# Graph-attention kernel: rows gathered once per unit in the four narrow edge passes, destination table made by TensorE, edge products in the third pass

## The chip, the cores and the metric

The kernel runs on one core of a Trainium2 chip. The metric is the device time of one execution in microseconds (us). The engines are named as the profile names them: PE is TensorE (PEld its weight loads), DVE is VectorE, ACT is ScalarE, POOL is GpSimd and SP is SyncE, which here only issues DMAs.

## The reference

Four graph blocks stand one behind the other, each behind a layer norm and a ReLU and with a residual. There are 3125 nodes of 256 features and 50,000 edges, sorted by their destination.

```python
x = x + gat_ln_elu(relu(ln(x)))        # layer 0: 8 heads of 32
x = x + gat2(elu(gat1(relu(ln(x)))))   # layers 1, 2: 8 heads of 64, then 1 of 256
x = x + attention_with_edge_term(...)  # layer 3: 1 of 256, logits + edge_attr @ w_e (64 values)
x = x + gat4(prelu(gat3(...)))         # layers 4, 5 with self loops: 4 of 128, then 1 of 256

# every layer
e     = leaky_relu(el[src] + er[dst] (+ edge term))
m     = segment_max(e, dst)
ex    = exp(e - m[dst]);  denom = segment_sum(ex, dst)
out   = segment_sum(ex / denom[dst] * h[src], dst)
```

## The kernel before

**Stages.** `prepare` builds index tables from the edge lists. Then node phases 0 to 6 and edge passes 0 to 5 alternate. Node phase n finishes the layer before, normalises, projects 25 blocks of 128 nodes on PE and writes a table of rows in DRAM: the projected features and the source logit of each head (`row` = 264, 520, 257, 257, 516, 257 values). Edge pass n gathers rows of that table by the edges' source, weighs them and sums them per destination.

**Tiling of an edge pass.** 128 edges are a tile, two tiles a unit, four units a group. There are 196 units, but a unit whose edges lie in more than one block of destinations is visited once for each, so a pass walks over 220 units: 55 groups, 440 tiles. The accumulator has `CW` columns for each block: 264, 520, 257, 257, 520 and 258. Passes 0, 2, 3 and 5 are narrow; passes 1 and 4 are wide (two matmuls a tile, `CW > 512`).

**One slot of the pipeline.** A slot works on three groups at once. For group g+1 and g, POOL has gathered rows (L993, one indirect DMA for each tile, 440 a pass) into a ring of four group buffers `e_rows`; before it writes over a unit it waits for `summed`, the matmuls that read it. DVE finds segment maxima of the logits (L1033, L1035, L1037), links tiles (L1046, L1049), bounds them (L1057 to L1062), makes the exponents (L1069 to L1082) and, last, `drop` (L1086). In passes 0, 1, 3 and 4 it then copies (or, in pass 3, adds the edge term to) the source logits of the next group: `source_logits`, L1016 to L1021, one instruction that waits for the rows of that group. In passes 2 and 5 PE reads the logits from the gathered rows itself. PE turns them (L1177), and with that the next slot's L1033 can start. For group g-1 the messages are rows times weight: ACT (L1296) and, in passes 0, 1 and 4, DVE (L1095) write them over the gathered rows. For group g-2 PE sums messages with a one-hot matrix (L1217, `sums(0)` to `sums(3)`, 16 or 32 matmuls) and DVE adds the sums to the accumulator (L1115), after it has rescaled it (L1105, L1107; the factor comes from PE L1198 and ACT L1276).

**Order in a slot.** Each engine works in the order of the code, which repeats for every group. On PE: sums(0), L1232, sums(1), L1238 and L1241, sums(2), L1247 and L1248, destination logits of the next group (L1187, 8 matmuls with `e_onehot_T`), L1198, sums(3), L1177. `e_onehot_T` is copied for each group by ACT (L1264) out of `onehot_nodes`, a table of bytes that stays in SBUF. `blocks_of` (L960) loads four block numbers into registers with a TENSOR_LOAD.

**Node phase 0 and prepare.** Node phase 0 also makes the one-hot tables, two groups beside each node block: bytes for `e_onehot` on DVE (L770), sent to DRAM by ACT (L840), and `onehot_nodes` on DVE (L774) from a row of destinations that a DMA spreads over all partitions (L513). `prepare` computes the edge term in four chunks: product L296 and sum L298 of 128x6272 values on DVE, stored, gathered in the order of the walk and turned by PE.

## Time and profile before

| | us |
|---|---|
| median of three runs | 4329.18 |
| lowest and highest of them | 4327.34, 4339.91 |
| profiled execution, its own time | 4343.25 |
| its span in the profile | 4341.5 |
| busy PE / DVE / ACT / POOL | 3484.2 / 2829.3 / 2534.0 / 2629.4 |
| mean granted clock of PE | 0.815 of full speed |

The profile is of one execution. Busy times are those of instructions; the issue of an indirect DMA counts as busy time of POOL, the landing of its rows doesn't. The granted clock has two levels, 1.0 (2.4 GHz) and 0.5 (1.2 GHz); a mean between them tells how the time was divided.

### The profile page before, as it was taken

What the parts mean: (1) busy time and instruction counts of PE and PEld (TensorE: products, weight loads), DVE (VectorE), ACT (ScalarE), POOL (GpSimd) and SP (SyncE); (2) the same over time, 40 slices, a digit from 0 to 9 for tenths busy, and PEclk for the clock granted to TensorE, in tenths of its full rate; (3) what the DMA queues carried; (4) which work ended last, traced back from release to release, by engine and by line L of the source; (5) the groups of instructions that cost most, each with busy time, mean ns of one, the idle gap of its engine ahead of it and who ended that gap; (6) DMA issues with size and microseconds to landing.
All of it is one profiled execution on the core that took longest, in us unless ns stands there. A gap on an engine that the chain in (4) does not pass through costs nothing. (4 is left out here: it accounts for less than half of the span.)

```text
span 4341.5 us, 78141 instructions
## 1 busy us (share of the span) xinstructions
PE 3484.2 (80%) x15162; PEld 2494.2 (57%) x15163; DVE 2829.3 (65%) x9332; ACT 2534.0 (58%) x7613; POOL 2629.4 (61%) x2900
## 2 busy tenths in 40 slices
PE   0458989668999986889876989865999995689994
PEld 0236666436777765666654666643777774456663
DVE  7867777777888874444444455566778788454445
ACT  0147777438999974555534555533788872355552
POOL 0267777347777715777735777734777760577772
PEclk9977777778999996776787677777999998677766
DMA  4754444347777723444455444446777763444444
GB/s 169 218 149 127 128 128 128 90 148 223 218 218 218 219 81 105 120 119 120 120 134 145 118 120 119 119 118 198 223 221 221 220 193 84 107 120 120 119 119 130
DMA packets 330843, 650.25 MB, mean 150 GB/s; under 512 B 70969, under 2 KB 199322, under 8 KB 330202
## 3 DMA queue, kind: packets, MB, share of 16 engines
q0 software_dynamic: 155168, 467.51, 39.2%
q1 hardware_dynamic: 165344, 172.72, 13.4%
q10 hardware_dynamic: 10202, 8.69, 0.6%
q14 instruction: 96, 0.79, 0.1%
q8 instruction: 33, 0.54, 0.1%
HBM read 590.86 MB, written 57.78 MB: 149 GB/s over the span
## 5 line engine op out<-in xcount | busy, mean ns | idle before, releaser
L993 POOL DMA_INDIRECT e_rows<-dram_rows_table,src_of x2640 | 2499.0, 947 | 1158.4 <-issue 721.3
L1217 PE MATMUL e_ps_sum<-e_rows,e_onehot 128*128 128x260 f32 (+3 forms) x7040 | 2290.1, 468 | 44.2 <-DVE acc L1115 34.4
L1217 PEld LDWEIGHTS e_ps_sum<-e_rows,e_onehot 128*128 128x128 f32 x7040 | 1473.1, 226 | 326.5 <-issue 66.6
L1296 ACT ACTIVATE e_rows<-e_rows 128x64 f32<-128x64 f32 (+3 forms) x5500 | 1611.2, 378 | 0.2
L1264 ACT ACTIVATE e_onehot_T<-onehot_nodes 128x1024 bf16 (+1 forms) x330 | 348.0, 1054 | 1018.3 <-PE e_ps_logits L1187 965.7
L1115 DVE TENSOR_TENSOR acc<-acc,e_ps_sum 128x520 f32 (+3 forms) x1320 | 672.2, 509 | 268.4 <-PE e_ps_sum L1217 127.0
L1033 DVE TENSOR_TENSOR_SCAN e_ps_logits<-e_pens,e_ps_logits 8x128 f32<-8x128 bf16 (+2 forms) x330 | 138.0, 418 | 442.0 <-PE e_ps_logits L1177 439.7
L1303 ACT ACTIVATE e_onehot<-e_bytes_in 128x1024 f32<-128x1024 uint8 x330 | 345.4, 1047 | 44.3 <-PE e_ps_sum L1217 44.3
L1095 DVE TENSOR_TENSOR e_rows<-e_rows,e_ps_weights 128x512 f32<-128x512 f32 (+1 forms) x660 | 343.6, 556 | 0.0
L872 PE MATMUL n_ps_proj<-n_wx,n_hT 128*128 128x258 f32 (+5 forms) x1100 | 329.8, 445 | 0.0
L859 PE MATMUL n_ps_hT<-ident,n_h 128*128 128x128 f32 x400 | 85.2, 320 | 277.5 <-DVE n_h L562 210.2
L787 POOL TENSOR_TENSOR n_small<-n_small,eps 128x1 f32<-128x1 f32 x125 | 35.0, 280 | 390.8 <-DVE n_small L556 286.5
L821 ACT ACTIVATE n_hT<-n_ps_hT 128x256 f32<-128x256 f32 (+1 forms) x150 | 67.8, 452 | 346.4 <-PE n_ps_hT L859 345.6
L872 PEld LDWEIGHTS n_ps_proj<-n_wx,n_hT 128*128 128x128 f32 x1100 | 215.5, 216 | 80.9 <-issue 61.2
L1238 PEld LDWEIGHTS e_ps_chain<-e_links,spread 1*128 1x128 f32 (+2 forms) x660 | 108.6, 205 | 247.2 <-DVE e_links L1049 222.5
L859 PEld LDWEIGHTS n_ps_hT<-ident,n_h 128*128 128x128 f32 x400 | 48.0, 156 | 322.7 <-DVE n_h L562 209.0
L1238 PE MATMUL e_ps_chain<-e_links,spread 1*128 1x16 f32 (+2 forms) x660 | 141.5, 288 | 110.7 <-DVE e_links L1049 110.6
L1105 DVE TENSOR_TENSOR acc<-acc,e_ps_rho 128x256 f32 (+1 forms) x330 | 168.4, 510 | 80.9 <-DVE acc L1115 64.7
L1232 PEld LDWEIGHTS e_ps_chain<-e_ends,pick 8*128 8x128 f32 (+2 forms) x660 | 117.8, 222 | 176.3 <-DVE e_ends L1037 111.2
L1187 PE MATMUL e_ps_logits<-e_er_parts,e_onehot_T 128*128 x2640 | 160.2, 173 | 71.7 <-DVEq L1011 44.4
L1247 PEld LDWEIGHTS e_ps_chain<-ident,e_links 1*128 1x128 f32 (+2 forms) x660 | 117.9, 222 | 163.6 <-issue 82.3
L1187 PEld LDWEIGHTS e_ps_logits<-e_er_parts,e_onehot_T 128*128 128x128 bf16 x2640 | 122.7, 100 | 103.8 <-issue 85.2
(162 smaller groups left out, 3429.7 us busy)
## 6 DMA issues: line engine op xcount, KB each, us to landing
e_rows<-dram_rows_table,src_of POOLq DMA_INDIRECT x2640
e_bytes_in<-dram_onehot SPq DMA_DIRECT2D x330, 128.0 KB
e_pens<-dram_pen SPq DMA_DIRECT2D x1265, 8.0 KB
n_dst_bcast<-dram_dst_local SPq DMA_DIRECT2D x55, 256.0 KB, 3.9
ea_in<-in_edge_attr SPq DMA_DIRECT2D x4, 3136.0 KB, 10.9
dram_rows_table<-n_tb SPq DMA_DIRECT2D x75, 128.5 KB, 2.8
dram_x_mid<-n_x_out SPq DMA_DIRECT2D x75, 128.0 KB, 2.3
n_in_x<-dram_x_mid SPq DMA_DIRECT2D x75, 128.0 KB, 2.6
```

The lines of the kernel that those rows point to most:

```text
L872: mm = nc.tensor.matmul(psum_f[t.b % 2][:, at:at + hi - lo], hT[:, t.b, k * P:(k + 1) * P], wx[:, k, lo:hi], start=(k == 0), stop=(k == L. ...
L993: nc.gpsimd.indirect_dma_start(out=rows[r][:, s, 0:L.row], out_offset=None, in_=io[f"rows{n}"][:, :], in_offset=bass.IndirectOffsetOnAxis( ...
L1033: v.tensor_tensor_scan(ps_el, pens[0:R8, p, 0, :], ps_el, LOW, ALU.add, ALU.max)
L1095: v.tensor_tensor(per_head(R[:, s, 0:F], H), per_head(R[:, s, 0:F], H), ps_weights[:, s:R8:GROUP].unsqueeze(2).to_broadcast([P, H, D]), AL ...
L1105: v.tensor_tensor(per_head(A[:, 0:F], H), per_head(A[:, 0:F], H), rho.unsqueeze(2).to_broadcast([P, H, D]), ALU.mult)
L1115: v.tensor_tensor(A, A, S, ALU.add).then_inc(st["added"].sem, 1)
L1187: mm = nc.tensor.matmul(ps_er[:, s, :, :].rearrange("p h c -> p (h c)"), onehot_T[:, s, :], er_parts[:, bass.ds(blocks[s // UNIT] * H, H), ...
L1217: mm = nc.tensor.matmul(ps_sum[k % sum_bufs][:, 512 * h:512 * h + HALF], onehot[:, q, s, :], rows[r][:, s, HALF * h:HALF * (h + 1)], start ...
L1238: nc.tensor.matmul(ps_links_all, sb["spread"][0:H, :], links[0:H, 0:20].rearrange("p (d s) -> p d s", d=2)[:, :, 0:GROUP], start=True, sto ...
L1264: nc.scalar.activation(onehot_T[:, :, :].rearrange("p s e -> p (s e)"), sb["onehot_T"][:, bass.ds(g * GE, GE)], ACT.Copy).then_inc(st["tur ...
L1296: m = nc.scalar.activation(R[:, s, h * D:(h + 1) * D], R[:, s, h * D:(h + 1) * D], ACT.Copy, scale=R[:, s, F + h:F + h + 1])
L1303: nc.scalar.activation(onehot[:, q, :, :].rearrange("p s d -> p (s d)"), bytes_in[:, q, :], ACT.Copy).then_inc(st["onehot"].sem, 1)
```

## The change

**Gathers.** In narrow passes (`by_unit`) POOL gathers each of the 196 units once, 392 gathers in place of 440, into a ring of 40 units, `e_units`. Messages go from there to four buffers `e_parts`, so they are no longer written in place. POOL waits for the messages of the group that read a unit 40 back, and, before it gathers unit k, for the landing of unit k-2, which it then counts in `landed`. Which places of the ring a group reads is known from two small tables, `unit_at` and `unit_need`, made in `prepare`: DVE and ACT load four places into registers (`units_of`), DVE loads one more number and waits for `landed` to reach it (`units_needed`). All narrow passes have `source_logits` now, in four copies (one for each unit) in place of one or none.

**Destination table.** `onehot_nodes` leaves SBUF. In node phase 0 PE spreads a row of destinations with a matmul of one row of ones (L927); ACT turns the even groups into the table (two Abs, one Relu), DVE the odd ones (two comparisons); ACT sends both to DRAM. In every pass SP loads 256 KB for each group into two buffers, and ACT's copy (L1264) is gone.

**Edge products.** They leave `prepare`. In the third pass (pass 2) DVE multiplies and sums the 512 values per partition of a group between the links and the bounds. In node phase 3 they are stored, gathered with two indirect DMAs of POOL, turned by PE and copied by DVE.

```diff
@@ edge_pass, DVE: source logits
-                dve.wait_ge(*st[f"rows{r}"].at(16 * GROUP * (c.turn(ahead) + 1)))
-                if L.edge_term:
-                    v.tensor_tensor(el[:, p, :], rows[r][:, :, F], sb["edge_term"][:, bass.ds(g * GROUP, GROUP)],
-                                    ALU.add).then_inc(st["el"].sem, 1)
-                else:
+                if not by_unit:
+                    dve.wait_ge(*st[f"rows{r}"].at(16 * GROUP * (c.turn(ahead) + 1)))
                     v.tensor_copy(by_tile(el[:, p, 0:R8]), rows[r][:, :, F:F + H]).then_inc(st["el"].sem, 1)
+                    return
+
+                from_units = units_of(mybir.EngineType.DVE, g)
+                dve.wait_ge(*st["landed"].at(units_needed(v, g)))
+                for k, unit in enumerate(from_units):
+                    tiles = slice(k * UNIT, (k + 1) * UNIT)
+                    if L.edge_term:
+                        m = v.tensor_tensor(el[:, p, tiles], unit[:, :, F],
+                                            sb["edge_term"][:, bass.ds(g * GROUP + k * UNIT, UNIT)], ALU.add)
+                    else:
+                        m = v.tensor_copy(by_tile(el[:, p, 0:R8])[:, tiles, :], unit[:, :, F:F + H])
+                m.then_inc(st["el"].sem, 1)
@@ edge_pass, POOL
+            if by_unit:
+                for k in range(UNITS):
+
+                    free = k - UNIT_RING + BLOCKS - 1
+                    if free >= 0:
+                        pool.wait_ge(*st["message_act"].at(len(act_steps) * (free // GROUP_UNITS + 1)))
+                        if dve_steps:
+                            pool.wait_ge(*st["message"].at(len(dve_steps) * (free // GROUP_UNITS + 1)))
+                    pool.sem_inc(st["gathering"].sem, 1)
+                    if k >= AHEAD:
+                        landed(k - AHEAD)
+                    for j in range(UNIT):
+                        at = (k % UNIT_RING) * UROW + j * L.row
+                        gather(units[:, at:at + L.row], sb["src_by_tile"][:, UNIT * k + j:UNIT * k + j + 1],
+                               st[f"rows{k % ring}"].sem)
@@ edge_pass, DVE: messages
-                R = rows[r]
+                R = parts_of(c, 1)
+                if by_unit and dve_steps:
+                    from_units = units_of(mybir.EngineType.DVE, u)
@@ edge_pass, ACT
-                if c.within(2):
-                    turned(g + 2)
@@ edge_pass, SP
+                sp.wait_ge(*st["er_ps"].at(g - 1))
+                sp.dma_start(onehot_T[:, p, :, :].rearrange("p s e -> p (s e)"),
+                             io["onehot_T"][bass.ds(g * P, P), :]).then_inc(st[f"turned{p}"].sem, 16)
@@ edge_pass, DVE: edge products of pass 2
+                v.tensor_tensor(view, view, ps_att.unsqueeze(1).to_broadcast([P, GROUP, EDGE_DIM]), ALU.mult)
+                v.drain()
+                v.tensor_reduce(sb["edge_term"][:, bass.ds(c.no * GROUP, GROUP)], view, AX_X, ALU.add).then_inc(
+                    st["ea_used"].sem, 1)
@@ prepare, DVE
-            for n in range(NCH):
-                w = min(CH, EPP - n * CH)
-                dve.wait_ge(s_eain[n % 2], 16 * (n // 2 + 1))
-                view = ea_in[:, n % 2, 0:w * EDGE_DIM].rearrange("p (j d) -> p j d", d=EDGE_DIM)
-                v.tensor_tensor(view, view, att_e[:, :].unsqueeze(1).to_broadcast([P, w, EDGE_DIM]), ALU.mult)
-                v.drain()
-                v.tensor_reduce(ea_out[:, n * CH:n * CH + w], view, AX_X, ALU.add).then_inc(s_eadone, 1)
@@ node phase 0, DVE: odd groups
-                    v.tensor_scalar(sb["onehot_T"][:, bass.ds(g * GE, GE)], dst_bcast[:, p, :], sb["lane"][:, 0:1],
-                                    None, ALU.is_equal).then_inc(st["oh_used"].sem, 1)
+                    for half in range(2):
+                        dve.wait_ge(*st["oh_spread"].at(2 * g + half + 1))
+                        v.tensor_scalar(of_nodes[:, b4, half * 512:(half + 1) * 512], ps_dst[half][:, :],
+                                        sb["lane"][:, 0:1], None, ALU.is_equal).then_inc(st["oh_used1"].sem, 1)
@@ node phase 0, ACT: even groups
+                        for half in range(2):
+                            act.wait_ge(*st["oh_spread"].at(2 * g + half + 1))
+                            nc.scalar.activation(apart[:, half, :], ps_dst[half][:, :], ACT.Abs,
+                                                 bias=minus_lane[:, 0:1]).then_inc(st["oh_used0"].sem, 1)
+                        nc.scalar.drain()
+                        nc.scalar.activation(of_nodes[:, b4, :], apart[:, :, :].rearrange("p h e -> p (h e)"),
+                                             ACT.Relu, scale=-1.0, bias=1.0).then_inc(st["oh_made"].sem, 1)
```

Pass 0, DVE, from the last exponent to the first scan of the next slot, before (`e_rows` are gathered rows, `rows1` counts what has landed in the second group buffer, `el_ps` PE's turned logits):

```order
L1082 TENSOR_TENSOR e_diff<-e_logit 128x64 [waits weights_ps]
L1086 TENSOR_TENSOR e_drop<-e_logit 1x8 [waits rho_ps]
L1016 ISA
L1021 COPY e_el<-e_rows 128x8x8 [waits rows1]
L1032 REGISTER_ALU [waits pens1]
L1033 SCALAR_TENSOR_TENSOR e_ps_logits<-e_pens,e_ps_logits 64x128 [waits el_ps]
```

The same place with the change:

```order
L1232 TENSOR_TENSOR e_drop<-e_logit 1x8 [waits rho_ps]
L1046 ISA
L1046 TENSOR_LOAD unit_at
L1053 ISA
L1053 TENSOR_LOAD unit_need
L1053 ISA x2
L1167 ISA [waits landed]
L1167 COPY e_el<-e_units 128x2x8
L1167 ISA
L1167 COPY e_el<-e_units 128x2x8
...
L1179 REGISTER_ALU [waits pens1]
L1180 SCALAR_TENSOR_TENSOR e_ps_logits<-e_pens,e_ps_logits 64x128 [waits el_ps]
```

Two register loads and four copies stand where one copy stood. The same sequence stands in passes 2, 3 and 5; in passes 2 and 5 nothing stood between `drop` and L1033.

Pass 2, DVE, from the links to the bounds, before:

```order
L1049 SCALAR_TENSOR_TENSOR e_links<-chain_pen,e_links,e_ps_chain 1x9
L1057 TENSOR_REDUCE e_bound<-e_ps_chain 8x2 [waits links_ps]
L1059 SCALAR_TENSOR_TENSOR e_seg<-e_pens,e_bound,e_seg 8x128
L1062 SCALAR_TENSOR_TENSOR e_top<-e_pens,e_bound,e_seg 8x128
```

With the change:

```order
L1196 SCALAR_TENSOR_TENSOR e_links<-chain_pen,e_links,e_ps_chain 1x9
L1135 TENSOR_TENSOR e_ea_in<-e_ea_in,e_ps_weights 128x512 [waits ea_in0]
L1137 ISA
L1137 TENSOR_REDUCE edge_term<-e_ea_in 128x8
L1204 TENSOR_REDUCE e_bound<-e_ps_chain 8x2 [waits links_ps]
```

The products stand between the links and the bounds that PE needs for the top.

Node phase 0, PE, one block of nodes in the loop, before (`n_hT` is the turned block, `n_ps_proj` its projection):

```order
L857 REGISTER_ALU [waits hT_sb]
L859 MATMUL n_ps_hT<-ident,n_h 128x128 [waits pre_done]
L859 MATMUL n_ps_hT<-ident,n_h 128x128
L867 REGISTER_ALU
L868 REGISTER_ALU [waits table_sb]
L872 MATMUL n_ps_proj<-n_wx,n_hT 128x272 [waits hT_sb]
L872 MATMUL n_ps_proj<-n_wx,n_hT 128x272
```

The same with the change, from the projection on:

```order
L916 MATMUL n_ps_proj<-n_wx,n_hT 128x272 [waits hT_sb]
L916 MATMUL n_ps_proj<-n_wx,n_hT 128x272
L922 ISA
L925 ISA [waits oh_in0]
L927 MATMUL ps_dst<-n_dst_row,n_one_row 128x512 [waits oh_used1]
L925 REGISTER_ALU
L927 MATMUL ps_dst<-n_dst_row,n_one_row 128x512 [waits oh_used1]
L925 ISA [waits oh_in1]
L927 MATMUL ps_dst<-n_dst_row,n_one_row 128x512 [waits oh_used0]
L925 REGISTER_ALU
L927 MATMUL ps_dst<-n_dst_row,n_one_row 128x512 [waits oh_used0]
L903 MATMUL n_ps_hT<-ident,n_h 128x128 [waits pre_done,hT_sb]
```

Four matmuls into the same two PSUM banks follow each projection; `oh_used1` is DVE's reading of them, `oh_used0` ACT's. The next block's L903 stands behind them.

## Rows read from the trace of the kernel before

**Rows 1.** The page, busy time, share of the span and instructions of each engine.

```profile
PE 3484.2 (80%) x15162; PEld 2494.2 (57%) x15163; DVE 2829.3 (65%) x9332; ACT 2534.0 (58%) x7613; POOL 2629.4 (61%) x2900
```

**Rows 2.** Windows by stage: stretch and length, busy us (instructions), PE's clock, DMA share, GB/s.

```profile
0.00:89.60 89.60, 5.44 (x22) 4.51 (x23) 67.69 (x63) 0.00 (x0) 6.57 (x10) 1.00 0.46 176
89.60:244.70 155.10, 62.34 (x150) 37.48 (x150) 127.76 (x193) 19.90 (x77) 34.38 (x50) 0.98 0.67 207
244.70:820.50 575.80, 496.59 (x1980) 345.57 (x1980) 403.39 (x1497) 414.83 (x1595) 416.90 (x440) 0.73 0.46 122
...
961.50:1579.50 618.00, 570.51 (x2860) 431.83 (x2860) 515.89 (x1442) 555.92 (x2035) 416.38 (x440) 0.97 0.73 207
...
1652.40:2225.30 572.90, 491.48 (x1980) 341.59 (x1980) 276.55 (x1166) 303.55 (x660) 416.22 (x440) 0.71 0.43 115
...
2310.10:2883.80 573.70, 493.04 (x1980) 340.63 (x1980) 284.84 (x1221) 303.47 (x660) 416.69 (x440) 0.71 0.43 115
...
3714.90:4289.40 574.50, 498.00 (x1980) 344.95 (x1980) 280.79 (x1221) 303.52 (x660) 416.38 (x440) 0.70 0.42 114
```

**Rows 3.** The gathers of line L993 in pass 0, idle before them, who waited.

```profile
L993 POOL DMA_INDIRECT e_rows<-dram_rows_table,src_of x440: 942/946/1045, 245.5 to 795.2; - x147
...
  PE e_ps_sum L1217: 17.4, 57
...
  DVE e_el L1021: 25.4, 26
```

**Rows 4.** Timeline of POOL in pass 0: one gather: start, duration, idle before.

```profile
559.75 0.95 POOL L993 DMA_INDIRECT e_rows<-dram_rows_table,src_of  x1 [0.30 <-issue]
```

**Rows 5.** The gathers of L993 in pass 3: who waited.

```profile
  DVE e_el L1018: 79.3, 51
```

**Rows 6.** Windows of single slots: pass 0 at low and high clock, pass 2 likewise.

```profile
568.93:580.47 11.54, 11.54 (x37) 8.06 (x38) 7.32 (x27) 6.64 (x27) 8.80 (x10) 0.50 0.48 128
590.70:599.25 8.55, 7.77 (x37) 5.12 (x37) 7.00 (x27) 6.38 (x25) 6.42 (x8) 0.90 0.46 127
1905.13:1916.60 11.47, 11.30 (x37) 8.10 (x38) 4.92 (x21) 5.07 (x13) 8.73 (x10) 0.50 0.44 119
1966.59:1975.10 8.51, 7.44 (x37) 4.94 (x37) 4.83 (x21) 5.05 (x12) 6.38 (x8) 0.92 0.47 120
```

**Rows 7.** Register loads of line L960 on DVE: ns minimum, median, maximum.

```profile
L960 DVEq TENSOR_LOAD <-block_of x654: 336/343/600, 279.6 to 4285.1; - x164
```

**Rows 8.** Timeline of DVE in pass 0, end of a slot at nearly full clock.

```profile
598.48 0.15 DVE L1086 TENSOR_TENSOR e_drop<-e_logit 1x8 f32<-1x8 f32 x1
598.57 0.21 DVE L1021 COPY e_el<-e_rows 128x64 f32<-128x64 f32 x1
```

**Rows 9.** Timeline in pass 2, end of a slot at nearly full clock.

```profile
1973.49 0.14 DVE L1086 TENSOR_TENSOR e_drop<-e_logit 1x1 f32<-1x1 f32 x1
...
1973.55 1.14 PE L1217 MATMUL e_ps_sum<-e_rows,e_onehot 128*128 128x257 f32 x4
...
1974.79 0.28 PE L1177 MATMUL e_ps_logits<-ident,e_rows 128*8 128x128 f32 x1
```

**Rows 10.** Timeline of DVE in prepare: the first edge product and the step behind the last.

```profile
17.49 6.69 DVE L296 TENSOR_TENSOR ea_in<-ea_in,att_e 128x6272 f32<-128x6272 f32 x1 [4.47 <-DMA ea_in<-in_edge_attr]
...
70.93 0.42 DVE L301 CAST src_f<-src_rows 128x512 f32<-128x512 int32 x1
```

**Rows 11.** Timeline in node phase 0: one block of nodes and the next one's norm.

```profile
182.78 0.41 DVE L562 TENSOR_SCALAR n_h<-n_in_x,n_small 128x256 f32<-128x256 f32 x1
...
183.25 0.69 PE L859 MATMUL n_ps_hT<-ident,n_h 128*128 128x128 f32 x2 [2.24 <-DVE n_h L562]
...
183.73 2.02 PE L872 MATMUL n_ps_proj<-n_wx,n_hT 128*128 128x272 f32 x4
...
184.27 0.75 DVE L774 TENSOR_SCALAR onehot_nodes<-n_dst_bcast,lane 128x1024 bf16 x1
...
188.35 0.41 DVE L562 TENSOR_SCALAR n_h<-n_in_x,n_small 128x256 f32<-128x256 f32 x1 [0.22 <-issue]
```

More of the change, by code:

```diff
@@ L230, in _ @@
             act.dma_start(sb["block_of"][0:1, :], io["walk_block"][0:WALK].unsqueeze(0)).then_inc(s_bi, 16)
+            act.wait_ge(s_t, 3)
+            with nc.allow_non_contiguous_dma(reason="one number per unit"):
+                for name, numbers in (("walk_unit_at", at_i), ("walk_unit_need", need_i)):
+                    act.dma_start(io[name].rearrange("(k p) -> p k", p=P), numbers[:, :]).then_inc(s_b, 16)
+            act.wait_ge(s_b, 48)
+            for name in ("unit_at", "unit_need"):
+                act.dma_start(sb[name][0:1, :], io["walk_" + name][0:WALK].unsqueeze(0)).then_inc(s_bi, 16)
             act.wait_ge(s_g[1], 16 * WALK_ROWS)
@@ L355, in _ @@
         def _(pe):
-            pe.wait_ge(s_in, 128)
-            for n, rows in enumerate((src_f, dst_f, ends, starts, ea_rows)):
+            pe.wait_ge(s_in, 144)
+            for n, rows in enumerate((src_f, dst_f, ends, starts)):
                 if n == 0:
@@ L392, in __init__ @@
         self.turn = first // NODE_RING + i
+        self.half = first // 2 + NODE_RING // 2 * i
     @property
@@ L781, in _ @@
             def _(pool):
+                if n == EDGE_TERM_PASS + 1:
+                    pool.wait_ge(*st["ea_store"].at(16))
+                    for k in range(WALK_ROWS):
+                        nc.gpsimd.indirect_dma_start(
+                            out=ea_rows[:, k, :], out_offset=None, in_=io["ea_units"][:, :],
+                            in_offset=bass.IndirectOffsetOnAxis(ap=sb["unit_i"][:, k:k + 1], axis=0)).then_inc(
+                                st["ea_got"].sem, 16)
                 def slot(behind):
@@ L914, in tmp @@
             return c.enter_context(nc.sbuf_tensor(f"e{n}_{name}", shape, dt))
-        rows = [tmp(f"rows{r}", [P, GROUP, CW]) for r in range(ring)]
+        if by_unit:
+            units = tmp("units", [P, UNIT_RING * UROW])
+            parts = tmp("parts", [P, ring, GROUP, CW])
+            last_maxima = tmp("last_maxima", [P, 2, R8])
+        else:
+            rows = [tmp(f"rows{r}", [P, GROUP, CW]) for r in range(ring)]
         bytes_in = tmp("bytes_in", [P, 2, GE], U8)
         onehot = tmp("onehot", [P, 2, GROUP, P])
-        onehot_T = tmp("onehot_T", [P, GROUP, P], BF16)
+        onehot_T = tmp("onehot_T", [P, 2, GROUP, P], BF16)
         er_parts = tmp("er_parts", [P, BLOCKS * H, 3], BF16)
@@ L963, in blocks_of, with parts_of, units_of, units_needed @@
             return got
+        def parts_of(c, back):
+            return parts[:, (c.r - back) % ring, :, :] if by_unit else rows[(c.r - back) % ring]
+        def units_of(kind, g):
+            _, got = nc.values_load_multi_w_load_instructions(
+                sb["unit_at"][0:1, bass.ds(g * GROUP_UNITS, GROUP_UNITS)], engines=(kind,), min_val=0,
+                max_val=UNIT_RING - 1, skip_runtime_bounds_check_because="a unit's place is a remainder")
+            return [units[:, bass.ds(place * UROW, UROW)].rearrange("p (j c) -> p j c", c=L.row) for place in got]
+        def units_needed(eng, g):
+            return eng.value_load(sb["unit_need"][0:1, bass.ds(g * GROUP_UNITS + GROUP_UNITS - 1, 1)], min_val=1,
+                                  max_val=UNITS)
         @blk.sync
@@ new lines, in landed @@
+            def landed(k):
+                pool.wait_ge(*st[f"rows{k % ring}"].at(16 * UNIT * (k // ring + 1)))
+                pool.sem_inc(st["landed"].sem, 1)
+            if by_unit:
+                for k in range(UNITS):
[7 more added lines that the diff above has]
+                        landed(k - AHEAD)
+                    for j in range(UNIT):
+                        at = (k % UNIT_RING) * UROW + j * L.row
+                        gather(units[:, at:at + L.row], sb["src_by_tile"][:, UNIT * k + j:UNIT * k + j + 1],
+                               st[f"rows{k % ring}"].sem)
+                for k in range(UNITS - AHEAD, UNITS):
+                    landed(k)
+            else:
+                for g in range(GROUPS):
+                    for s in range(GROUP):
+                        if s % UNIT == 0:
+                            if g >= ring:
+                                pool.wait_ge(*st["summed"].at(GROUP_UNITS * (g - ring) + s // UNIT + 1))
+                            pool.sem_inc(st["gathering"].sem, 1)
+                        step = g * GROUP + s
+                        gather(rows[g % ring][:, s, 0:L.row], sb["src_of"][:, step:step + 1],
+                               st[f"rows{g % ring}"].sem)
@@ L1145, in slot @@
                     tile_chain(c)
+                if c.within(0) and n == EDGE_TERM_PASS:
+                    edge_products(c)
                 if at_work:
-                    messages(u, r, 0, 4)
+                    messages(u, c, 0, 4)
                 if c.within(0):
@@ L1152, in slot @@
                 if at_work:
[L1153 removed]
+                    messages(u, c, 4, 8)
                 if summing:
```

286 lines of the change are left out of this document (175 added, 111 removed).

## Prediction

> **What bounds the kernel now.** I read the page's busy shares first [rows 1], then the windows by stage [rows 2], the gathers of one pass and who waits for them [rows 3 to 5], single slots at either clock [rows 6], and the few instructions between two slots [rows 8, 9]. The page names no engine: PE is busy 80% of the span, the others about 60%. The stages tell more. The four narrow passes take 575.8, 572.9, 573.7 and 574.5 us although DVE has 403 us of work in the first and 277 to 285 in the others. What they share is POOL. A gather takes 0.95 us and 0.30 of issue, 1.25 together [rows 4]; 440 of them are 550 us, which is the stretch from the first (245.5) to the last (795.2), and some 25 us for the last group are the rest of the pass. POOL waited for a free buffer only 17.4 us [rows 3]. So a narrow pass goes at 10.0 us a group, eight gathers, and the source logits of pass 3 wait for rows 79.3 us [rows 5].
>
> But PE is just behind. Its granted clock in narrow passes is 0.70 to 0.73, so it had the high level 40 to 46% of the time. A slot in pass 0 takes 11.54 us at the low level, with PE busy throughout, and 8.55 at nearly the high one; in pass 2 it is 11.47 and 8.51 [rows 6]. With 46% of the time at high level pass 0 makes a group in 1/(0.46/8.55 + 0.54/11.54) = 9.94 us, POOL's pace: low-clock slots are slower than the gathers and let them run ahead, high-clock slots use that up. What the change gives depends on the slots at either level, and on the clock.
>
> **Gathers, the gain.** 392 gathers by 1.25 us are 490 us, 8.9 us a group in place of 10.0. That is 60 us a pass, if nothing else were late. At the low clock PE alone needs 11.5 us, so those slots gain nothing. Only high-clock slots could.
>
> **Gathers, the price on DVE.** Behind `drop` DVE now loads the places, loads the need, waits for `landed` and makes four copies, each with a register step; PE's turn (L1177) and the next slot's first scan wait for the last of them. A register load takes 0.34 us [rows 7]; two are 0.7, and I add 0.5 for the dispatch and register steps around them and 0.4 for the three further copies (0.09 apart as those of [rows 8], with a step each), both estimates. Today the copy starts 0.09 us behind the start of `drop` and lasts 0.21 [rows 8]. So `el` comes about 1.4 us later (bounds: 0.5, if the loads are overlapped with the exponents, and 2.0). In pass 0 DVE's own chain ends the high-clock slot (7.00 busy of 8.55 in order, copy last), so it grows by 1.5, and by 0.25 for the loads ahead of the messages: 10.3 us. At the low level PE ends the slot, I add 0.2: 11.7. With the same share of high clock: 1/(0.46/10.3 + 0.54/11.7) = 11.0 us a group, 1.0 over now, +55 us; with shares from 0.7 to 0.2 it is +37 to +75. Some of the loads will lie in waits: I take **+45**.
>
> The Trainium skill, DMA: Bandwidth & Descriptors, section "Latency and other measured facts", puts a `tensor_load` at about 600 ns at least. Here the median is 0.34 us [rows 7] and the measurement decides; by the page pass 0 would grow by another 0.5 us a high-clock group, some 13 us in all.
>
> In passes 2, 3 and 5 the copies are hidden in part: at high clock PE has sums(3), 1.14 us, from 1973.55 to 1974.69 and turns the logits at 1974.79, while `drop` starts at 1973.49 [rows 9]. `el` ready at 1973.49 + 1.9 = 1975.4 is 0.6 to 0.7 us behind that. So high-clock slots become 9.2 us, low-clock ones 11.3 as now (sums(3) is about twice as long there). At the present 0.41 of high clock: 1/(0.41/9.2 + 0.59/11.3) = 10.33, +18 us a pass; at 0.6 it is 9.9, at 0.8 9.55, -25. Since the waits for rows go (79 us in pass 3 [rows 5]), the high share may rise somewhat. I take **-8 each for passes 3 and 5**, bounds -45 and +18.
>
> **Edge products.** Per group of pass 2, 512 values by two instructions: L296 takes 6.69 us for 6272 [rows 10], that is 0.55 each, with a drain about 1.3. They stand ahead of the bounds, for which PE waits. In a high-clock slot DVE has 4.83 us of work in 8.51 [rows 6], so part of it falls in a gap, and I count 0.5 there and 0.1 at the low level. Pass 2: 9.7 and 11.4, at 0.42 10.6, +33; at 0.8 zero. **+15**, bounds -20 and +40.
>
> **New waits.** POOL waits for the landing of unit k-2, and its next gathers are queued behind that; the two gathers of unit k-1 between them take 2.5 us, and I cost the wait at nothing. If a landing took longer, each 0.1 us would be 20 us a pass (196 units). SP waits for the last destination logits ahead of the new 256 KB load; the pens and bytes queued behind it wait for later events of the same slot anyway. 0.
>
> **prepare.** DVE's first product starts at 17.49 and the next step at 70.93 [rows 10]: 53.4 us go. The casts behind them then wait for the index gathers and for two trips of ACT's DMAs to DRAM that the products cover today. **-44**, bounds -35 and -53. New table steps are small and lie in the same wait.
>
> **Node phase 0.** One block now takes 5.1 to 5.6 us (L562 at 182.78 and 188.35 [rows 11]), and 127.76 of the stage's 155.1 are DVE [rows 2]. DVE's two L774 at 0.75 become two comparisons of 512 from PSUM for one group, less work. But there is a chain now: L859 0.69, L872 2.02, two spreads of 512 columns (0.5 each at most, as L872's four matmuls of 272), ACT's Abs, a spread for the odd group, and DVE's two comparisons (for these 0.6 each, from L562's 0.41 for 256 values), and only behind those, in DVE's order, the next norm; PE's next L859 is behind the odd spreads as well. From the end of L562 at 183.19 that is 0.7 + 2.0 + 0.5 + 0.6 + 0.5 + 1.2 = 5.5, and with a norm of 0.4 and hand-overs 6.6 us a block: 25 by 1.5 are **+36**, bounds +5 (the chain overlaps) and +50. Node phase 3 gets the store, two gathers, four turns and two copies at its end: **+3**.
>
> **Wide passes.** ACT loses a copy a group, but PE is 570 of 618 us busy in pass 1 and ACT is not last; SP moves 256 KB more a group at a DMA share of 0.73 [rows 2]. **0**, bounds -15 and +20.
>
> **Sum.** 45 + 15 - 16 - 44 + 36 + 3 = +39 on the profiled execution's 4343.25: 4382. That execution was 14 us over the median of the runs, 4329.18. Against the median: **4368 us**.
>
> **Rivals.**
>
> *The high clock returns (0.22).* PE's low clock would be a result of its waits for rows. For it: the narrow passes have such waits and 0.70 to 0.73, and pass 1, paced by PE itself, has 0.97 [rows 2, 3, 5]. Against it: in pass 0 the waits for rows are 25.4 us in 26 places and the clock is as low; the low-clock slots have no gap in PE and do not rise at once. Then pass 0 is at 10.3 (+14), pass 2 at 9.7 (-17), passes 3 and 5 at 9.2 (-44 each): 4329 - 91 - 5 = **4233 us**. The Trainium skill, TensorE: Matmul & The Clock Gate, section "HAM oscillation — how this bites in real kernels", ties the fall to 1.2 GHz to gaps in which PE waits for DMA, which speaks for this case; the trace agrees only in part, since PE is 86% busy at 0.73 of the clock.
>
> *All four passes go at POOL's new pace (0.08).* It needs the loads to overlap as well: -60 each, 4329 - 240 - 5 = **4084 us**.
>
> *The clock falls further (0.12), slower.* The new chain makes gaps on PE in each high-clock slot, in every narrow pass. If the high share falls to 0.2: pass 0 11.4 (+75), pass 2 11.0 (+56), passes 3 and 5 10.8 (+44 each): 4329 + 219 - 5 = **4543 us**. It decides against the kernel once the share is under about 0.4.
>
> *The parts cancel (0.08).* Node phase 0 at +5 and the loads half hidden: pass 0 +25, pass 2 0, the others -20 each: 4329 + 25 - 40 - 44 + 5 + 3 = **4278 us**; with the phase at +36 it is 4309.
>
> **Chances.** The forecast has 0.50, with 4320 to 4420 as its own range. The range over the cases is 4215 to 4450: it leaves out POOL's pace and most of the fallen clock. This kernel's measurement tells about 0.3%, 13 us, from no change. Faster: 0.22 + 0.08 + 0.05 and a little of the forecast, 0.37. Within: 0.10. Slower: 0.12 and most of the forecast, 0.53.
>
> **What would show it.** POOL's gathers of a narrow pass end some 60 us or more before the pass does, and POOL waits for messages. DVE's L1167 starts about 1.3 us behind L1232; PE's turn waits for `e_el`, not for rows. Slots of pass 0 at high clock take over 10 us, of pass 3 about 9.2. `prepare` ends near 45 us; node phase 0 takes about 190. The forecast is wrong if slots of passes 3 and 5 at high clock are at 8.9 or less, if the clock of narrow passes leaves 0.65 to 0.8, or if the L1167 sequence takes under 0.8 us.

## The result, and the profile after

| us | before | changed |
|---|---|---|
| median | 4329.61 | 4461.64 |
| lowest and highest | 4327.34, 4339.91 | 4455.81, 4469.05 |
| profiled execution's span | 4341.5 | 4467.2 |

Both are medians of four runs. The changed kernel is slower: 1.030 of the time before, 95% interval 1.0277 to 1.0325. The forecast was slower as well, but by 39 us; measured are 132 in the medians and 126 in the spans of the profiled executions, and 4461.64 lies outside the range of 4215 to 4450.

The windows by stage of the changed kernel, with the columns of [rows 2], tell where the time is. The rows are prepare, node phase 0, and passes 0, 1, 2, 3 and 5:

```profile
0.00:55.80 55.80, 4.58 (x18) 3.65 (x19) 15.48 (x63) 0.02 (x1) 4.11 (x8) 1.00 0.26 46
55.80:254.60 198.80, 120.45 (x260) 46.34 (x260) 126.34 (x194) 84.82 (x160) 34.47 (x50) 1.00 0.48 162
254.60:895.70 641.10, 554.95 (x1980) 370.46 (x1980) 436.07 (x1661) 362.86 (x1540) 371.64 (x392) 0.70 0.43 122
...
1035.80:1649.00 613.20, 566.35 (x2860) 430.79 (x2860) 515.88 (x1441) 503.57 (x1980) 417.63 (x440) 0.97 0.77 233
...
1724.50:2319.40 594.90, 518.10 (x1980) 356.17 (x1980) 373.43 (x1495) 257.67 (x606) 371.01 (x392) 0.67 0.50 148
...
2405.40:2998.50 593.10, 525.57 (x1980) 354.61 (x1980) 310.42 (x1385) 257.44 (x605) 371.08 (x392) 0.66 0.44 125
...
3830.60:4414.30 583.70, 489.48 (x1980) 332.93 (x1980) 312.86 (x1440) 267.21 (x660) 371.12 (x392) 0.73 0.45 127
```

Against [rows 2]: prepare -33.8, node phase 0 +43.7, pass 0 +65.3, pass 2 +22.0, pass 3 +19.4, pass 5 +9.2, pass 1 -4.8. POOL has less work (371 in place of 417 us a pass), and yet all four narrow passes are longer. PE's busy time rose from 497 to 555 us in pass 0 with the same matmuls, and its clock fell from 0.73 to 0.70: more of the pass ran at the low level. In pass 3 the clock went from 0.71 to 0.66.

POOL no longer sets the pace. These are its gathers in pass 0, as [rows 3]:

```profile
L1087 POOL DMA_INDIRECT e_units<-dram_rows_table,src_by_tile x392: 940/946/1064, 255.4 to 792.3; - x196
...
  DMA e_units<-dram_rows_table,src_by_tile: 23.3, 32
  DVE e_parts L1244: 7.6, 14
  ACT e_parts L1443: 2.1, 7
```

The last gather starts at 792.3, and the pass ends at 895.7. Before, these were 25 us apart, now 103, and in passes 2, 3 and 5 they are 66 to 74 apart. POOL waited 23.3 us for landings and about 10 for messages.

What came in its place stands between `drop` and the next scan. DVE's timeline in pass 0, as [rows 8]:

```profile
604.89 0.15 DVE L1232 TENSOR_TENSOR e_drop<-e_logit 1x8 f32<-1x8 f32 x1
606.14 0.60 DVE L1167 COPY e_el<-e_units 128x16 f32 x4 [1.10 <-issue]
607.31 0.42 DVE L1180 TENSOR_TENSOR_SCAN e_ps_logits<-e_pens,e_ps_logits 64x128 f32<-64x128 bf16 x1 [0.57 <-PE e_ps_logits L1324]
```

The first copy starts 1.25 us behind `drop` (before: 0.09), DVE idle for 1.10 of them while its register loads run, and the four last 0.60 (before: 0.21). Together that is 1.55 us on the chain. Over the whole pass, DVE stood idle ahead of these copies for 65.5 us, 1.19 a slot:

```profile
L1167 DVE COPY e_el<-e_units 128x16 f32 x220 | 34.3, 208 | 65.5 <-issue 36.7 <-POOLq L1094 28.7
```

`POOLq L1094` is POOL's count of what has landed. These 28.7 us are of 22 slots, 1.30 each, and the others have 1.11, so that most of it is the same load time, but the row alone doesn't part the two.

Single slots show it at either level, as [rows 6]: pass 0 at the low and mostly high one, pass 3 likewise.

```profile
355.93:368.52 12.59, 12.07 (x37) 8.15 (x38) 8.06 (x30) 7.01 (x32) 9.15 (x11) 0.50 0.50 139
526.53:537.14 10.61, 8.83 (x36) 5.69 (x35) 7.67 (x30) 6.39 (x28) 7.52 (x9) 0.82 0.50 145
2503.32:2515.44 12.12, 11.47 (x37) 7.81 (x38) 5.62 (x26) 4.74 (x12) 8.51 (x9) 0.50 0.48 132
2515.44:2525.14 9.70, 7.42 (x37) 5.11 (x38) 5.52 (x26) 4.92 (x13) 6.87 (x8) 0.94 0.49 136
```

At the low clock PE had no gap in the slot of pass 0 and 0.17 us in that of pass 2 [rows 6]; in these slots it has 0.52 and 0.65.

In node phase 0, the timeline of DVE over one block, as [rows 11], with PE's spread of the odd group:

```profile
152.41 0.41 DVE L566 TENSOR_SCALAR n_h<-n_in_x,n_small 128x256 f32<-128x256 f32 x1
152.74 2.36 DVE L779 TENSOR_TENSOR n_onehot_bytes<-iota,dst_in_block 128x1024 uint8<-128x1024 f32 x2
156.76 1.18 PE L927 MATMUL ps_dst<-n_dst_row,n_one_row 1*128 1x512 bf16 x2 [0.35 <-ACT n_apart L871]
157.40 1.41 DVE L787 TENSOR_SCALAR n_onehot_nodes<-ps_dst,lane 128x512 bf16<-128x512 f32 x2 [2.30 <-PE ps_dst L927]
...
159.49 0.41 DVE L566 TENSOR_SCALAR n_h<-n_in_x,n_small 128x256 f32<-128x256 f32 x1
```

A block takes 7.08 us (before: 5.57 [rows 11]), and DVE waits 2.30 of them for PE's spread of the odd group, which waits until ACT has read the even one.

### The profile page after: what moved, and what is told of

The parts are those of the page before. It is cut to its first block and busy times, and to the rows that moved or that the text cites. A ratio compares the mean times of both kernels' runs of the same rounds, so it can differ in the third digit from the quotient of the medians.

```text
span 4467.2 us, 86404 instructions
## 1 busy us (share of the span) xinstructions
PE 3650.3 (82%) x15272; PEld 2546.9 (57%) x15273; DVE 2963.4 (66%) x10215; ACT 2308.8 (52%) x7424; POOL 2449.4 (55%) x2708
## 5 line engine op out<-in xcount | busy, mean ns | idle before, releaser
L1087 POOL DMA_INDIRECT e_units<-dram_rows_table,src_by_tile x1568 | 1484.9, 947 | 904.9 <-issue 450.1
L1364 PE MATMUL e_ps_sum<-e_parts,e_onehot 128*128 128x257 f32 (+2 forms) x3520 | 1484.0, 565 | 7.8 <-issue 6.5
L1087 POOL DMA_INDIRECT e_rows<-dram_rows_table,src_of x880 | 834.0, 948 | 332.8 <-issue 256.7
L1364 PEld LDWEIGHTS e_ps_sum<-e_parts,e_onehot 128*128 128x128 f32 x3520 | 870.5, 273 | 180.2 <-issue 22.3
L1364 PE MATMUL e_ps_sum<-e_rows,e_onehot 128*128 128x260 f32 x3520 | 880.2, 395 | 40.2 <-DVE acc L1264 36.3
L1443 ACT ACTIVATE e_parts<-e_units,e_parts 128x32 f32 (+1 forms) x2640 | 849.1, 400 | 0.6 <-ACT e_parts L1430 0.2
L1264 DVE TENSOR_TENSOR acc<-acc,e_ps_sum 128x520 f32 (+3 forms) x1320 | 671.9, 509 | 256.6 <-issue 138.6
L1443 ACT ACTIVATE e_rows<-e_rows 128x64 f32<-128x64 f32 (+1 forms) x2860 | 762.5, 356 | 0.0
L1364 PEld LDWEIGHTS e_ps_sum<-e_rows,e_onehot 128*128 128x128 f32 x3520 | 636.1, 190 | 144.7 <-issue 49.0
L813 POOL TENSOR_TENSOR n_small<-n_small,eps 128x1 f32<-128x1 f32 x125 | 35.7, 286 | 553.3 <-DVE n_small L560 372.6
L903 PE MATMUL n_ps_hT<-ident,n_h 128*128 128x128 f32 x400 | 85.8, 322 | 251.4 <-DVE n_h L566 185.5
L1324 PE MATMUL e_ps_logits<-ident,e_el 128*8 128x128 f32 (+2 forms) x330 | 119.9, 363 | 188.4 <-DVE e_el L1167 112.6
L1244 DVE TENSOR_TENSOR e_rows<-e_rows,e_ps_weights 128x512 f32<-128x512 f32 x385 | 244.9, 667 | 0.0
```

The costliest lines, as they stand in the source:

```text
L1087: nc.gpsimd.indirect_dma_start(out=to, out_offset=None, in_=io[f"rows{n}"][:, :], in_offset=bass.IndirectOffsetOnAxis(ap=index, axis=0)).t ...
L1244: v.tensor_tensor(per_head(R[:, s, 0:F], H), per_head(row, H), ps_weights[:, s:R8:GROUP].unsqueeze(2).to_broadcast([P, H, D]), ALU.mult).t ...
L1264: v.tensor_tensor(A, A, S, ALU.add).then_inc(st["added"].sem, 1)
L1324: nc.tensor.transpose(ps_el_turned, el[:, p, :], ident[:, :]).then_inc(st["el_ps"].sem, 1)
L1364: mm = nc.tensor.matmul(ps_sum[k % sum_bufs][:, 512 * h:512 * h + HALF], onehot[:, q, s, :], M[:, s, HALF * h:HALF * (h + 1)], start=(j == ...
L1443: m = nc.scalar.activation(R[:, s, h * D:(h + 1) * D], row[:, h * D:(h + 1) * D], ACT.Copy, scale=R[:, s, F + h:F + h + 1])
```

## Experiments

Theory 1: the register loads and copies between `drop` and the scan lengthen the chain from slot to slot. Theory 2: the clock of PE follows, so that neither relief nor burden is passed on at its face value. The rivals: theory 3, the ring itself (its waits, the landed counter) is slow; theory 4, the 256 KB of destination table a group disturb the narrow passes.

**Gathers undone.** `a_oldgather`:

```diff
-    by_unit = not wide
+    by_unit = False
+    copied = L.edge_term or H > 1
```

(and `source_logits` as before)

> The changed kernel with the gathers, the messages in place and the source logits of all passes as they were before; destination table and edge products stay changed. Theory 1 (the place and need loads and copies between drop and the next scan lengthen DVE's chain) and theory 3 (the ring, its waits and the landed counter are what is slow) both expect passes 0, 3 and 5 back at 573 to 577 us and pass 2 at 575 to 585 (it keeps the edge products), in all about 4345 us. Theory 4 (256 KB of destination table a group slows the narrow passes) expects passes 0, 3 and 5 to stay over 583 us.

4355.87 us, 1.0046 of before (1.0029 to 1.0063). Its passes 0, 2, 3 and 5 take 574.4, 576.3, 570.3 and 569.1 us. With the table loaded by DMA (share 0.50 in pass 5 against 0.42) the narrow passes are as fast as before. This execution, 4343.19 us, is the shortest of four, so that the others have some 13 us more than its passes show, far from the 116 of the change. POOL's pace could hide a cost of the table here, but in the changed kernel too PE waits for `e_onehot_T` only once a pass, for 6 to 9 us. So theory 4 falls, and the loss of the passes comes with the new gathers. The rest of the change costs 0.5%; edge products hide behind POOL's pace (576.3 against 572.9).

**Loads moved.** `a_hoist` keeps everything, but issues the two register loads ahead of `group_maxima` (the bounds) in the same slot, here the main lines:

```diff
+                if c.within(1) and by_unit:
+                    places(c.no + 1)
                 if c.within(0):
                     group_maxima(c)
@@ source_logits
-                from_units = units_of(mybir.EngineType.DVE, g)
-                dve.wait_ge(*st["landed"].at(units_needed(v, g)))
+                from_units, need = held.pop("el")
+                dve.wait_ge(*st["landed"].at(need))
```

> The changed kernel, with DVE's loads of the places and of the need moved ahead of the bounds of the same slot, so that behind drop only the wait and the four copies stand. Theory 1: slots of pass 0 at high clock about 1 us shorter (8.9 to 9.1), pass 0 -35 to -60 us, the other narrow passes -10 to -30 each, 4340 to 4400 in all. Theory 3: no change beyond 10 us in any pass.

4357.06 us, 1.0046 (1.0028 to 1.0064): 105 us less than the changed kernel (110 by the two ratios, since the kernel before took 4338.9 beside it), for the place of two loads. Its windows of passes 0, 2, 3 and 5:

```profile
257.60:860.40 602.80, 503.24 (x1980) 346.01 (x1980) 431.11 (x1661) 362.94 (x1540) 371.42 (x392) 0.78 0.47 130
1687.90:2275.30 587.40, 474.09 (x1980) 337.08 (x1980) 376.83 (x1495) 255.25 (x606) 371.09 (x392) 0.74 0.51 150
2361.00:2929.20 568.20, 494.47 (x1980) 349.79 (x1980) 312.22 (x1385) 256.90 (x605) 371.10 (x392) 0.69 0.46 130
3761.80:4311.70 549.90, 472.37 (x1980) 333.74 (x1980) 313.14 (x1440) 268.32 (x660) 371.00 (x392) 0.73 0.48 134
```

That is -38, -8, -25 and -34 us. The 8 of pass 2 are under the 10 to 30 expected and the 34 of pass 5 over them. The ring, its waits and the landed counter are unchanged, so theory 3 falls as the main cause, and theory 1 holds. DVE's idle time ahead of the copies went from 65.5 to 6.5 us in pass 0, and the part put down to the landed count from 28.7 to 6.0:

```profile
L1173 DVE COPY e_el<-e_units 128x16 f32 x220 | 32.5, 206 | 6.5 <-POOLq L1094 6.0 <-issue 0.3
```

Of these 59 us the pass got 38; its scan now waits 47.3 us for PE's turned logits in place of 31.4. Passes 3 and 5 are faster than before the change, by 6 and 25 us. DVE's work is the same within 6 us; the copies now follow `drop`:

```profile
587.03 0.15 DVE L1238 TENSOR_TENSOR e_drop<-e_logit 1x8 f32<-1x8 f32 x1
587.11 0.67 DVE L1173 COPY e_el<-e_units 128x16 f32 x4
```

Pass 0 stays 27 us over before. A slot of it at 0.84 of the clock takes 9.96 us (before 8.55 at 0.90, and 8.9 to 9.1 were expected). DVE's work in it, 7.6 of 9.96 us, leaves little slack wherever the loads stand; that this is the cause was not tested by itself.

**The same loads on the kernel before.** `b_loads` was meant to add them alone.

```diff
+                if not wide:
+                    for k in range(2):
+                        blocks_of(mybir.EngineType.DVE, g)
```

> The kernel before with nothing but two register loads of four values each put on DVE ahead of the source logits' copy in narrow passes that have one (0 and 3). Theory 1: slots of pass 0 at high clock grow by 0.8 to 1.2 us and its high-clock share falls, pass 0 +30 to +55 us; pass 3, where the copy waits for rows anyway, +0 to +10. Theory 3: both within 5 us of before, since loads overlap.

0.9996 (0.9986 to 1.0005), but the trace has no such loads (654 on DVE, as in [rows 7]): unused, they were dropped. It tells nothing. `b_loads_used` lets each value address a copy of one column:

```diff
+                        at = blocks_of(mybir.EngineType.DVE, g)[3]
+                        v.tensor_copy(spare[:, k:k + 1], sb["iota"][:, bass.ds(at, 1)])
```

> b_loads had its loads dropped as unused and tells nothing. Here the kernel before gets, in passes 0 and 3, two register loads behind drop whose value each addresses a copy of one column. In these passes the copy of the source logits starts about 1.1 us later. Theory 1: in pass 0 high-clock slots 8.8 become about 9.9 and the pass takes 20 to 50 us more; pass 3, whose copy waits for rows 79 us, 0 to 15 more. Theory 3 (the ring is what is slow): under 10 us in both together.

1.0016 (1.0007 to 1.0025), 3 to 11 us. In the profiled execution, the slowest of ten, pass 0 takes 588.6 us (+13), pass 3 574.7 (+1). That is less than theory 1 expected, and not clear of the 10 us of theory 3. The loads and small copies hold DVE for 52 us in pass 0, 0.95 a slot, where the change adds 1.55. But DVE waits less for what comes next: for rows 6.2 in place of 25.4 us, for PE's turn 35.7 in place of 60.9. Two kernels tell more.

**POOL relieved alone.** `b_halfgather`, the kernel before with half the gathers of narrow passes, here the main lines (rows of the other tiles stay zero):

```diff
+                    if not wide and s % 2:
+                        continue
```

> The kernel before, but in narrow passes only the even tiles are gathered (220 gathers, 5.0 us a group); the odd tiles keep zeros, so their messages are left out of the result. It shows what relief of POOL alone can give. The rival that the high clock returns once PE waits for no rows expects 8.6 to 8.9 us a group, 480 to 500 us a pass, 4030 to 4060 in all. Theory 2 (the clock falls with the other gaps as well, so that only part of the gain is kept) expects 9.4 to 9.9 a group, 530 to 555 a pass, 4170 to 4270 in all, with the high-clock share at 0.4 to 0.6.

0.9645 (0.9617 to 0.9674):

```profile
250.30:791.20 540.90, 474.22 (x1972) 331.82 (x1972) 393.23 (x1487) 413.48 (x1594) 208.14 (x220) 0.78 0.28 75
1629.70:2153.10 523.40, 451.72 (x1972) 322.53 (x1972) 274.55 (x1156) 301.94 (x659) 207.86 (x220) 0.77 0.25 70
2244.60:2771.70 527.10, 455.94 (x1972) 325.21 (x1972) 282.94 (x1211) 302.51 (x659) 207.91 (x221) 0.76 0.25 69
3609.00:4135.80 526.80, 460.47 (x1972) 328.26 (x1972) 278.76 (x1211) 301.88 (x659) 207.85 (x220) 0.76 0.25 69
```

POOL's gathers set the pace before, that is shown (their issue and their traffic were halved together, and this doesn't part them). But with them out of the way a pass gives back 35 to 50 us and not the 80 that slots of 8.55 us alone [rows 6] would give (55 by 8.55 and a tail of 25 are 495, before 576). Nothing waits for rows here but the first group (in pass 0 DVE, 1.7 us, once, against 25.4 [rows 3]), and the clock is 0.76 to 0.78 and not 0.97. The gathers of pass 0, which wait for free buffers here:

```profile
L1000 POOL DMA_INDIRECT e_rows<-dram_rows_table,src_of x220: 940/944/1059, 251.1 to 763.8; - x110
...
  PE e_ps_sum L1224: 262.7, 136
...
  DVE e_el L1028: 1.7, 1
```

The rival that the high clock returns once row waits are gone falls. Theory 2 fits: the total is in its 4170 to 4270, though three of the passes are a little under its 530. What holds the clock down is not shown by this run. The Trainium skill, TensorE: Matmul & The Clock Gate, section "HAM oscillation — how this bites in real kernels", ties the fall to 1.2 GHz to gaps in which PE waits for DMA; here the waits for rows are gone and nearly four fifths of the fall stay (0.78 against 0.73 before and 0.97 in pass 1), so that the trace doesn't agree.

`b_half_loads` adds the two used loads to that:

> b_halfgather (half of the gathers of narrow passes left out, odd tiles zero) with the two used register loads of b_loads_used behind drop in passes 0 and 3. In b_loads_used they cost 13 us in pass 0 and 1 in pass 3. If that was small because POOL's pace of 10 us a group held the pass anyway, they cost more here, where POOL holds nothing: pass 0 541 to 570 to 595 us, pass 3 527 to 540 to 555, with a lower high-clock share in both. If loads are cheap in themselves, pass 0 stays under 556 and pass 3 under 530.

0.9791 (0.9775 to 0.9808), 59 us more than `b_halfgather`:

```profile
251.80:827.20 575.40, 495.80 (x1972) 339.05 (x1972) 413.57 (x1597) 413.63 (x1594) 208.32 (x220) 0.75 0.26 70
...
2287.00:2827.00 540.00, 470.58 (x1972) 329.18 (x1972) 298.76 (x1321) 302.29 (x659) 208.22 (x220) 0.75 0.25 68
```

The same loads cost 34.5 us in pass 0 and 13 in pass 3 where POOL holds nothing, against 13 and 1 where it does. The 13 of pass 3 are not clear of chance: pass 2, whose code is unchanged, moved by 7. This is how the change ate its own gain: it took away POOL's pace, behind which the loads would have cost little, and put them on the chain that came next.

**Node phase 0.** `a_olddst`: the table by DVE from a row spread by DMA, stored and loaded as in the change.

```diff
-                    for half in range(2):
-                        dve.wait_ge(*st["oh_spread"].at(2 * g + half + 1))
-                        v.tensor_scalar(of_nodes[:, b4, half * 512:(half + 1) * 512], ps_dst[half][:, :],
-                                        sb["lane"][:, 0:1], None, ALU.is_equal).then_inc(st["oh_used1"].sem, 1)
+                    dve.wait_ge(*st[f"oh_in{p}"].at(16 * (t.no + 1)))
+                    v.tensor_scalar(of_nodes[:, b4, :], dst_row[:, p, :],
+                                    sb["lane"][:, 0:1], None, ALU.is_equal).then_inc(st["oh_used1"].sem, 1)
```

> The changed kernel, but node phase 0 makes the destination table on DVE, from a row that a DMA spreads over the partitions, as before; it is still stored in DRAM and loaded in every pass. If the chain of spread, Abs and comparison sets the 7.1 us a block, the stage goes from 198.9 to 155 to 165 us and the kernel to 4420 to 4430. If the stores of 256 KB a group set it, the stage stays over 190.

4467.67 us, no gain, where 4420 to 4430 were expected. Its windows of node phase 0 and of pass 3:

```profile
55.50:233.90 178.40, 63.06 (x152) 37.97 (x152) 116.19 (x199) 19.88 (x76) 38.29 (x50) 0.97 0.80 261
2372.40:2991.60 619.20, 555.27 (x1980) 376.37 (x1980) 311.37 (x1385) 258.09 (x605) 371.11 (x392) 0.61 0.43 119
```

The stage went from 198.8 to 178.4, between the two values expected (155 to 165, over 190): the chain through PE and ACT is 20 of its 44 us. It stays 23 over the kernel before with its table in SBUF, although DVE has 12 us less to do, since DVE waits for landings, 30.3 us for the spread rows and 19.3 for the nodes, against 3.9 and 7.9 before:

```profile
L786 DVE TENSOR_SCALAR n_onehot_nodes<-n_dst_row,lane 128x1024 bf16<-128x1024 bf16 x55 | 26.6, 484 | 30.5 <-DMA n_dst_row<-dram_dst_local 30.3
L558 DVE BATCH_NORM_STATS2 n_small<-n_in_x 128x6 f32<-128x256 f32 x25 | 10.7, 427 | 19.3 <-DMA n_in_x<-in_x 19.3
```

Storing the table is new there, and the DMA share rose from 0.67 [rows 2] to 0.80; that the stores make the landings late was not tested by itself. And pass 3, whose code is that of the changed kernel, took 619.2 us in place of 593.1, at a clock of 0.61 in place of 0.66, which ate the gain. `a_shift` asks how far a pass of fixed code moves: two more clearings of the accumulator at the start of pass 0.

> The changed kernel with two more clearings of the accumulator at the start of pass 0, some 11 us of DVE, and nothing else: the later passes run the same code, only at another time. If a pass's time is set by its code alone, passes 2, 3 and 5 come to 595, 593 and 584 us within 3. If it also hangs on how the clock's ups and downs fall, as pass 3 in a_olddst (619 us with the same code) suggests, at least one of them moves by over 8 us with its high-clock share.

1.0310 (1.0293 to 1.0328). Passes 2, 3 and 5 took 593.9, 589.7 and 589.1 us, against 594.9, 593.1 and 583.7. They moved by 1.0, 3.4 and 5.4 us: more than the 3 of a time set by the code alone, less than the 8 of the other case, so that neither is borne out. The 26 us of pass 3 in `a_olddst` stay unexplained, beyond that its clock was lower.

**Edge products.** `a_hoist_edgelate` has them behind the bounds:

```diff
-                if c.within(0) and n == EDGE_TERM_PASS:
-                    edge_products(c)
                 if at_work:
                     messages(u, c, 0, 4)
                 if c.within(0):
                     group_maxima(c)
+                if c.within(0) and n == EDGE_TERM_PASS:
+                    edge_products(c)
```

> a_hoist with the edge products of pass 2 behind the bounds and not ahead of them. If it is their place (PE waits 22 us for the bounds) that costs, pass 2 goes from 587 to 555 to 565 us. If it is DVE's added work of 1.3 us wherever it stands, pass 2 stays at 580 or more.

1.0041 (1.0026 to 1.0057); pass 2 at 587.2 us, as in `a_hoist`, 587.4. The place doesn't matter. `a_hoist_noedge` leaves them out (one small copy stands for them, and their 256 KB a group are still loaded):

> a_hoist with the product and the sum of the edge products left out of pass 2 (one small copy stands for them; the edge term of layer 3 is wrong). If these two instructions are what makes pass 2 (587 us) longer than pass 5 (550), which has the same loop, pass 2 comes to 550 to 558. If it is their 256 KB a group by DMA or something else, it stays at 570 or more.

0.9952 (0.9935 to 0.9968); pass 2 takes 555.1 us. So it is the two instructions and not the DMA that cost some 32 us in a pass that POOL doesn't hold, though DVE is busy only two thirds of it (pass 5, whose code is unchanged, moved by 11 us between these two runs). PE's row for the top shows a wait, first in `a_hoist`:

```profile
L1404 PE MATMUL e_ps_chain<-ident,e_links 1*128 1x1 f32 x110 | 24.1, 286 | 61.5 <-DVE e_top L1215 61.4
```

then with the products behind the bounds, then without them:

```profile
L1404 PE MATMUL e_ps_chain<-ident,e_links 1*128 1x1 f32 x110 | 23.6, 282 | 5.9 <-DVE e_top L1215 5.4
L1402 PE MATMUL e_ps_chain<-ident,e_links 1*128 1x1 f32 x110 | 26.1, 304 | 11.7 <-DVE e_top L1213 11.6
```

But this wait isn't the whole cost. Behind the bounds the products leave only 5.9 us of it, PE is idle for 73 us of the pass in place of 113, and yet the pass is as long, because PE's busy time went from 474 to 515 us at a clock of 0.68 in place of 0.74. That is theory 2 at its plainest; why the clock fell stays open. What prepare gained, 34 us, pass 2 gives back, unless it is left at POOL's pace.

**Versions put together.** `a_best` is `a_hoist` with the table by DVE, edge products behind the bounds, and in pass 0 the loads at the head of the slot and one load for the messages, here in part:

```diff
+                if c.within(1) and by_unit and dve_steps:
+                    places(c.no + 1)
                 if c.within(0):
                     tile_maxima(c)
```

> a_hoist with the table of node phase 0 by DVE, edge products behind the bounds, in pass 0 the loads at the head of the slot (where DVE waits for PE) and one load of places for the messages in place of two. Theory 1 expects pass 0 at 575 to 590, the rest as in a_hoist less 40 in node phase 0 and 25 in pass 2: 4260 to 4290 us, 1 to 2% under the kernel before. Theory 3 expects no less than 4320.

4321.5 us, 0.9966 (0.9953 to 0.9979), a little under the kernel before, and short of the 4260 to 4290 expected: pass 0 took 596.9 us, pass 2 585.4. It is at the edge of what theory 3 allows. What is missing are some 23 us in pass 2, 7 to 22 in pass 0 and 13 in prepare with node phase 0 (230.3), while passes 3 and 5 take 562 and 550 us. `a_mixed` gathers by unit only in passes 3 and 5, where that pays:

```diff
-    by_unit = not wide
+    by_unit = n in (3, 5)
+    copied = by_unit or L.edge_term or H > 1
```

> Units gathered once only in passes 3 and 5, with the loads ahead of the bounds; passes 0 and 2 gather as before, pass 2 with the edge products behind the bounds; table of node phase 0 by DVE. Added up from the passes seen so far: prepare and node phase 0 230 us, pass 0 574, pass 2 576, pass 3 562, pass 5 550, the rest as measured: 4280 to 4295 us, 1.0 to 1.3% under the kernel before. If the gains of passes 3 and 5 hang on what the passes ahead of them do, it is above 4310.

4286.37 us, 0.9884 (0.9867 to 0.9900), under 2% but clear of noise, and the fastest of all that compute the whole reference. Prepare with node phase 0, and the narrow passes:

```profile
0.00:227.10 227.10, 66.98 (x168) 41.21 (x169) 130.86 (x258) 19.89 (x77) 42.39 (x58) 1.00 0.68 216
227.10:803.30 576.20, 502.64 (x1980) 348.88 (x1980) 403.19 (x1496) 362.42 (x1540) 417.36 (x440) 0.77 0.52 147
1632.20:2205.40 573.20, 488.47 (x1980) 342.05 (x1980) 344.07 (x1275) 254.35 (x606) 416.55 (x440) 0.71 0.55 165
2289.40:2854.00 564.60, 494.28 (x1980) 345.61 (x1980) 313.53 (x1385) 256.53 (x605) 370.81 (x392) 0.70 0.46 131
3685.70:4234.80 549.10, 475.17 (x1980) 335.33 (x1980) 314.29 (x1440) 268.36 (x660) 370.81 (x392) 0.73 0.47 135
```

Here the stages added up as expected, each within 4 us. Behind POOL's pace the edge products cost pass 2 nothing (573.2 against 572.9), so that prepare and node phase 0 keep their gain, 17.6 us together.

Over all kernels with the unit gathers, the place of the loads parts passes 3 and 5 clearly. Pass 3 takes 562 to 568 us in the five that have them ahead of the bounds and 590 to 619 in the three that have them behind `drop`; pass 5 takes 539 to 553 and 584 to 589.

## Why the prediction was wrong

**Right.** POOL set the pace (`b_halfgather`). The new sequence behind `drop` was put at 1.4 us later for `el` and measured 1.55; `a_hoist` shows that its loads are what made passes 3 and 5 slower, and 38 of the 65 us of pass 0. Node phase 0's chain was put at 6.6 us a block and is 7.1, 1.5 over the block before, as the sum had it: +44 for +36. Wide passes were put at 0 and moved by -5 and +2; node phase 3 by +1 for +3. The wait for landings delays no pass's end, as the gathers end 66 to 103 us before it.

**The step that failed: from the slots to the passes.** The prediction worked out, with the clock as it was, +55 for pass 0, +33 for pass 2 and +18 for each of passes 3 and 5, 124 us in all. It then took +45, +15, -8 and -8, since "the high share may rise somewhat" once waits for rows are gone and loads might lie in waits. Measured are +65, +22, +19 and +9, 116 in all. The discount of 80 us was not worked out from any row; [rows 5] shows that there are waits for rows, not what the clock does without them. The loads' time didn't lie in waits either: DVE's idle time ahead of the copies is 1.19 us a slot in pass 0, the 1.2 at which the loads and their steps were put. The premise on the clock was tried by `b_halfgather`: with almost no wait for rows the clock rises from between 0.70 and 0.73 to between 0.76 and 0.78, no further. With the change it was 0.70, 0.67, 0.66 and 0.73, so that only pass 5 kept any of the rise.

That the sum with the clock as it was comes near is in part luck. It is 10 us short in pass 0, 11 too long in pass 2 and 9 in pass 5, and the clock did change, down in three passes and up in pass 5.

**Terms mis-sized.** prepare: -44 forecast, -34 measured. The products' 53.4 us are gone, but two DRAM trips came out from behind them, and DVE waits 12.35 and 6.29 us for these:

```profile
38.12 0.69 DVE L303 TENSOR_TENSOR starts<-dst_rows,dst_before 128x512 f32<-128x512 int32 x1 [12.35 <-DMA dst_after<-dram_walk_rows]
...
52.29 0.88 DVE L336 MEMSET chain_pen<- 8x990 bf16 x1 [6.29 <-DMA chain_rows<-dram_chain]
```

The bound given for it, -35, was missed by 1 us. Slots were put too short at either level: low-clock ones of pass 0 at 11.7 us and of pass 3 at 11.3, where those shown have 12.59 and 12.12; high-clock ones of pass 3 at 9.2, where the one shown has 9.70.

**The range** was drawn around the discounted sum. With the same-clock sum, 4343 - 8 + 124 + 3 = 4462 for the profiled execution, against 4469 measured, its middle would have been at 4448 for the median, and 4462 inside. The rival in which the clock falls further came nearest: its direction (0.73 to 0.70, 0.71 to 0.66) was right in three passes of four, its high-clock share of 0.2 too low (0.32 to 0.46 measured).
